# Time mix in the hybrid block: from two stages in a loop pass to three, with the states, the solve and the projections of three different steps side by side

### Which function is being tuned?

```python
xx = jnp.pad(x, ((0, 0), (1, 0), (0, 0)))[:, :Tx] - x
lo = jnp.tanh(jnp.einsum('btc,dc->btd', x + xx * time_maa_x, maa_w1)).reshape(Bx, Tx, 4, 32)
lo = jnp.einsum('btgk,gkc->gbtc', lo, maa_w2)
xm = x[None] + xx[None] * (lo + time_maa)
xrg, xwa, xk, xv = (xm[0], xm[1], xm[2], xm[3])
r, k, v = xrg @ Wr.T, xk @ Wk.T, xv @ Wv.T
# g, w, kk, a, ma, mk: low-rank projections of xrg, xwa and xk, with tanh, sigmoid, softplus
def step(s, inp):                       # one token, 16 heads of 16 x 16
    q_, w_, k_, v_, a_, b_ = inp
    sa = jnp.einsum('bhij,bhj->bhi', s, a_)
    s = s * w_[:, :, None, :] + sa[..., None] * b_[:, :, None, :] + v_[..., None] * k_[:, :, None, :]
    return (s, jnp.einsum('bhij,bhj->bhi', s, q_))
_, y = jax.lax.scan(step, s0, (qt, wt, kt, vt, at, bt))
y = group_norm(y) * ln_w + ln_b + rk * v
return y * g @ Wo.T
```

### Which lines change?

The loop pass now holds three steps: the corrected values, states and outputs of step i - 1, the solve of step i, and the front and the products of step i + 1. The norm of step i + 2 is in it too, on VectorE. The rounds of the solve are spread over the pass, before, among and after the states, and pieces of the front stand between the states. Tiles that now live across two passes exist twice, and the loop body is written out for even and odd passes. There are 17 passes in place of 16: the first has no states, the last but one has no front, and the last has states and outputs alone. `Bh` and `Kh` are made by GpSimd instead of VectorE. PSUM banks are given out anew. What is computed, and the size of each instruction, stay as they were. `tile` is `e.matmul` with `skip_group_check=True`.

```diff
-        aa, e2, sq, Pt = cht("aa"), cht("e2"), cht("sq"), cht("Pt")
+        rT, kT = cht("rT"), cht("kT")
+        vT, gT, rkv = (two(n, [P, HF, T]) for n in ("vT", "gT", "rkv"))
...
         MKA = sb("MKA", [P, 2, U, 4, CH])
...
+        MBh, MKh = two("MBh", [P, 3, U * P]), two("MKh", [P, 3, U * P])
+        Mp, Xp, Xq = (sb(n, [P, CH * CH]) for n in ("Mp", "Xp", "Xq"))
...
+                def chunk_ends(j, first=False):
+                    whole = view(Pt, CH - 1, [[CH, U * NCH], [0, CH]])
+                    def by_chunk(tile, at):
+                        return view(tile, at, [[CH, U * NCH], [1, CH]])
+                    e.wait_ge(fvec.sem, fvec.at(j, "Kt"))
+                    if not first:
+                        e.wait_ge(spe.sem, spe.at(j - 1, "trK"))
+                    ends.done(e.tensor_tensor(by_chunk(Bh, 0), by_chunk(BK, 0), whole, ALU.mult), "Bh")
+                    ends.done(e.tensor_tensor(by_chunk(Kh, 0), by_chunk(BK, HF * T), whole, ALU.mult), "Kh")
+                def body(i, norms=True):
+                    mixed(i + 1)
+                    if norms:
+                        norm(i + 2)
+                    decays(i)
+                    chunk_ends(i + 1)
...
+                def body(i, odd, fronts=True, norms=True, solves=True, cores=True):
+                    front = Front(i + 1, 1 - odd) if fronts else None
+                    core = Core(i - 1, 1 - odd) if cores else None
+                    if solves:
+                        for b in range(4):
+                            masked_k(i, odd, b)
+                        bonus(i, odd)
+                        solve(i, 1, 4)
                     if front:
...
+                        front.shift()
+                    if solves:
+                        solve(i, 5, 8)
+                    for g in range(4):
+                        if front:
+                            front.mixed(g)
+                        if solves:
+                            solve(i, 9 + g, 9 + g)
+                    if core:
+                        core.corrected()
+                    if norms:
+                        norm(i + 2)
+                    if solves:
+                        solve(i, 13, 14)
+                    if norms:
+                        normed(i + 2)
+                    if solves:
+                        solve(i, 15, 18)
+                    if core:
+                        core.inputs()
                     if front:
...
+                        front.keys()
+                    if core:
+                        core.local()
+                    for n in states:
+                        if core:
+                            core.state(n)
+                        if front:
+                            if n == 0:
+                                front.rates()
+                            elif n == 1:
+                                front.key_scale()
+                            elif n == 2:
+                                front.keys_scaled()
+                                front.squares()
+                            elif n == 3:
+                                front.softplus()
+                            elif n == 5:
+                                front.scans()
+                            elif n == 6:
+                                front.key_decay()
+                                front.key_norm()
+                        if solves and n in (4, 7):
+                            solve(i, 19 + (n == 7), 19 + (n == 7))
                     if front:
...
+                        front.removal()
+                        front.decayed()
+                    if core:
+                        core.outputs()
                     if front:
...
+                        front.queries()
+                    if solves:
+                        solve(i, 21, 22)
+                    if core:
+                        core.centred()
+                    if solves:
+                        solve(i, 23, CH - 2)
+                        solved(i)
                     if front:
...
                         for b in range(4):
...
                         front.project()
                         front.keys()
+                    if core:
+                        core.local()
                     if front:
                         front.gates()
+                    if solves:
+                        tokens(i, odd)
+                    if front:
                         front.logs()
...
                         front.decays()
...
+                    if solves:
+                        values(i, odd)
                     if front:
                         front.products()
...
+                        front.removal()
+                        front.queries()
...
+                    if not first:
+                        e.wait_ge(sact.sem, sact.at(j - 1, "RW"))
+                    begin_tiles()
+                    for bank in (0, 2, 1, 3):
...
+                def tokens(i, odd, n):
+                    src = (vT[odd], At, Bh, Kh)[n]
+                    if n == 2:
+                        e.wait_ge(ends.sem, ends.at(i, "Kh"))
+                    for u in units:
+                        h, s = divmod(u, SUB)
+                        ins = e.transpose(PS[:, 4 + n, u * P:u * P + P], src[:, h, s * P:s * P + P], ident)
+                    spe.done(ins, f"tr{'VABK'[n]}")
+                def values(i, odd, u):
+                    if u == 0:
+                        e.wait_ge(mvec.sem, mvec.at(i, "KQ3"))
+                        e.wait_ge(sact.sem, sact.at(i, "VN"))
+                        begin_tiles()
+                    for n in range(8):
+                        at = n * HS
+                        for c in chunks:
+                            ins = tile(PS[rows(c), 4, u * P + at:u * P + at + HS], MKA[rows(c), n // 4, u, n % 4, :],
+                                       VN[odd][rows(c), u, at:at + HS])
+                    if u == U - 1:
+                        spe.done(ins, "W1")
...
+                def body(i, odd, fronts=True, solves=True, cores=True):
+                    front = Front(i + 1) if fronts else None
+                    core = Core(i - 1, 1 - odd) if cores else None
+                    if solves:
+                        products_k(i)
                     if front:
+                        e.wait_ge(ovec.sem, ovec.at(i, "rkv"))
                         front.shift()
...
+                    if core:
+                        if solves:
+                            e.wait_ge(oact.sem, oact.at(i, "gT"))
+                        core.corrected()
                     if front:
                         front.low()
                         front.mixed()
+                    if core:
+                        if solves:
+                            e.wait_ge(mvec.sem, mvec.at(i, "KQ3"))
+                        core.transitions()
+                    if front:
                         front.project()
                         front.keys()
+                    if core:
+                        core.inputs()
+                    if front:
+                        front.key_ranks()
                         front.gates()
                         front.squares()
...
+                    if core:
+                        if front:
+                            e.wait_ge(fact.sem, fact.at(i + 1, "tk1"))
+                        core.from_vec("YL")
+                    if solves and not core:
+                        e.wait_ge(mvec.sem, mvec.at(i, "KQ3"))
+                    for n in states:
+                        if solves and n < 4:
+                            tokens(i, odd, n)
+                        if core:
+                            core.state(n)
+                        if solves and n >= 4:
+                            values(i, odd, n - 4)
+                    if core:
+                        if front:
+                            e.wait_ge(fvec.sem, fvec.at(i + 1, "ssm"))
+                        core.outputs(0)
+                        core.outputs(1)
+                        core.mean()
                     if front:
...
+                        products_b(i + 1, 1 - odd)
+                    if core:
+                        core.variance()
+                    if core:
+                        core.from_act("yln")
+                        core.out()
                     if front:
...
+                body(0, 0, cores=False)
+                with e.Fori(0, PAIRED) as n:
+                    body(n * 2 + 1, 1)
+                    body(n * 2 + 2, 0)
+                body(STEPS - 3, 1)
+                body(STEPS - 2, 0)
+                body(STEPS - 1, 1, fronts=False)
+                body(STEPS, 0, fronts=False, solves=False)
```

More of the change, by code:

```diff
@@ L1 @@
 from contextlib import ExitStack
-from itertools import islice
 import numpy as np
@@ L217, in build_time_mix @@
[L217 to L224, removed]
@@ L236, in build_time_mix, with in_chunks @@
[L236 to L245, removed]
+        def in_chunks(tile):
```

(198 more changed lines are left out.)

680 lines of the change are left out of this document (297 added, 383 removed).

### What does the profiler show before the change?

One profiled execution on the slowest core, in us unless ns is written; L12 is line 12 of the kernel. 1 busy time (PEld: TensorE's weight loads), 2 busy tenths in 40 slices (PEclk: granted clock), 3 DMA queues, 4 the chain that ended last, 5 costly groups with the idle time before them and its releaser, 6 DMA issues. The chain is left out here.

```text
span 2433.0 us, 62300 instructions
## 1 busy us (share of the span) xinstructions
PE 1747.3 (72%) x25378; PEld 1222.0 (50%) x25378; DVE 1759.6 (72%) x3602; ACT 800.9 (33%) x1488; POOL 173.0 (7%) x212
## 2 busy tenths in 40 slices
PE   3766766766676676676676743488888688588887
PEld 2544544544554454454454532355555566355555
DVE  3756866766866766766765864799998466699996
ACT  3324424424324423424324320222222466222221
POOL 0100110110010010010010000000000122000000
PEclk8766675675675675675775665699999899799999
DMA  1000000000000000000000003000000000000000
GB/s 59 6 16 2 15 15 2 15 15 3 15 15 3 15 15 3 15 15 3 15 15 3 11 11 111 0 0 0 0 0 0 18 0 0 1 13 13 13 13 18
DMA packets 22653, 30.55 MB, mean 13 GB/s; under 512 B 1184, under 2 KB 21792, under 8 KB 22048
## 3 DMA queue, kind: packets, MB, share of 16 engines
q1 hardware_dynamic: 22432, 27.02, 3.4%
HBM read 18.63 MB, written 8.39 MB: 11 GB/s over the span
## 5 line engine op out<-in xcount | busy, mean ns | idle before, releaser
L1458 PE MATMUL ffn_gu<-WG,ffn_xqT 128*128 128x352 f32 x1024 | 331.6, 478 | 73.5 <-DVE ffn_hh L1339 42.3
L1458 PEld LDWEIGHTS ffn_gu<-WG,ffn_xqT 128*128 128x128 f32 x1024 | 195.3, 196 | 199.8 <-DVE ffn_hh L1339 60.3
L530 DVE TENSOR_TENSOR tm_Xp<-tm_Xp,tm_tmp 128x30 f32<-128x30 f32 (+14 forms) x480 | 205.6, 428 | 16.5
L1481 PE MATMUL ffn_pdn<-WD,ffn_hqT 128*128 128x256 f32 (+1 forms) x768 | 191.2, 394 | 0.0
L530 DVE TENSOR_TENSOR tm_tmp<-tm_Mp,tm_Xp 128x30 f32<-128x30 f32 (+14 forms) x480 | 158.0, 329 | 12.3
L849 PE MATMUL mixps<-tm_SS,tm_AT 32*32 32x32 f32 x2048 | 61.5, 234 | 138.8 <-DVE tm_SS L530 57.0
L1481 PEld LDWEIGHTS ffn_pdn<-WD,ffn_hqT 128*128 128x128 f32 (+1 forms) x768 | 136.5, 191 | 45.5 <-issue 31.8
L849 PE MATMUL mixps<-tm_xm,tm_mix_weights 128*128 128x256 f32 (+1 forms) x576 | 139.4, 388 | 8.8 <-POOL tm_xm L325 7.9
L849 PE MATMUL mixps<-tm_AQm,tm_BK 64*32 64x256 f32 x2048 | 135.3, 601 | 13.5 <-ACT tm_AQm L668 13.5
L1404 ACT ACTIVATE ffn_sg<-ffn_gu 128x704 f32<-128x704 f32 x64 | 48.5, 757 | 273.9 <-PE ffn_gu L1458 273.9
L530 DVE TENSOR_TENSOR tm_SS<-mixps,tm_Hs 128x64 f32<-128x64 f32 x128 | 28.7, 224 | 145.6 <-PE mixps L849 144.9
(11 more groups left out here) (234 smaller groups left out, 3510.3 us busy)
## 6 DMA issues: line engine op xcount, KB each, us to landing
tm_xres<-x SPq DMA_DIRECT2D x16, 256.0 KB, 2.7
tm_xin<-x SPq DMA_DIRECT2D x16, 256.0 KB, 3.1
after_time_mix<-tm_xres SPq DMA_DIRECT2D x16, 256.0 KB, 2.1
X<-after_time_mix SPq DMA_DIRECT2D x4, 1024.0 KB, 12.1
out<-X SPq DMA_DIRECT2D x16, 256.0 KB, 2.1
tm_mix_weights<-mix SPq DMA_DIRECT2D x1, 2380.0 KB, 8.5
w_gu_raw<-wgu SPq DMA_DIRECT2D x1, 1408.0 KB, 6.3
rec_weights<-rec SPq DMA_DIRECT2D x1, 1026.0 KB, 4.9
```

Of the source, the lines that this page charges most:

```text
L530: vec.done(e.tensor_tensor(out, a, b, op), name)
L1458: ins = e.matmul(gu[:, chunk, 0:FH], xqT[:, t, h, :], WG[:, h, chunk, :], start=h == 0, stop=h == HF - 1)
L1481: ins = e.matmul(pdn[:, t, :], hqT[0:kn, t, m, :], WD[0:kn, m, :], start=m == 0, stop=m == len(FK) - 1)
```

### What were the times without the change?

| quantity | value |
|---|---|
| time, median of 3 runs | 2428.28 us (2425.74 to 2437.92) |
| profiled execution, its own time | 2434.83 us |
| its span | 2433.0 us |
| PE busy (matmuls) | 1747.3 us, 72% |
| DVE busy | 1759.6 us, 72% |
| ACT busy | 800.9 us, 33% |
| POOL busy | 173.0 us, 7% |
| mean granted TensorE clock | 0.763 |

### What was expected?

TensorE was to bound each pass: 68 us plus 7 for dependences, 75 us. With edges, 165 + 14 x 75 = 1215 us against 1421, 206 less; with a few us of clock, 2215 us, between 2130 and 2300.

### What happened to the run time?

Faster: a run takes 1.5% less time than it did.

The changed kernel takes 2398.59 us (median of four, 2395.75 to 2404.14), the kernel before 2433.1 us on the same occasions: a ratio of 0.9853, with a 95% interval of 0.9822 to 0.9884. It is faster by 1.5%. About 9% had been forecast.

What follows compares the result with a forecast made beforehand.

Steps and rivals of the forecast that it cites:

- That the kernel would be faster: Whole kernel: 206 us less from the passes plus a few us of clock, with 0.94 for faster by over 0.5%.
- the edges: Incomplete passes: 65 us for the one without states, 60 without a front, 40 for the last, 165 in the sum.
- TensorE as the new floor: Each full pass: TensorE's 59.5 us busy plus 8.6 us of gaps ending in "issue", kept, make 68 us.
- The remaining dependences: Turn of a pass, plus each engine's one fixed order: waits estimated at 7 us, making 75 us a full pass.
- The case put against the forecast: Full pass: states, solve and front wait in turn, 92 us a pass, 2460 us in all; slower had 0.04.
- the turn of the pass: Between passes: group norm, output projection, opening, products, masks, each in turn on one engine; within the 7 us for dependences.
- The wait of VectorE for the states: Ahead of the state additions: VectorE idles 9.2 us a step; solve rounds and front pieces would go into those gaps.
- Two instructions off VectorE: VectorE's work: the change takes two instructions off it; no separate size was given.
- A few us of clock: Stretch with granted clock at 0.55: a denser TensorE wins a few us, bringing the forecast to 2215 us.

### Why was the prediction wrong?

**The main cause.** The change was expected to cut a full pass from 88.8 to 75 us, and it measured 86.7, because TensorE waited 21.3 us a pass for other engines where 7 us had been allowed. In the old loop it had waited 16.9 us a step. The largest single part of the 21.3 us is one wait of about 8 us for the normed output (`tm_yT`), at the end of the pass, and it comes from the order in which TensorE and VectorE take turns. With TensorE doing the next step's products with the keys and its opening inside that wait, and VectorE masking these products before it adds the result, the kernel took 2340.2 us instead of 2398.6. With ten solve rounds moved from behind the states to ahead of them, it took 2360.5 us. With both it took 2307.5 us, and a full pass 80.4 us. So the order accounts for 6.3 of the 11.7 us by which the pass was missed. The rest is short waits for other engines, which neither move took away.

**That the kernel would be faster, and the edges.** Right in direction, with 1.5% in place of 9%. The edges, that is the pass without states, the one without a front and the last, were put at 65, 60 and 40 us, 165 together. From where the first step began before, 164.4 - 88.8 = 76 us, to the first result, at 219.8, lie 144 us, of which one full pass is 86.7. That leaves 57 us, and with the 60.4 and 48.1 us of the last two the edges come to 166 us. The sum is that close by luck, as two misses of 8 us cancel.

**TensorE as the new floor, 59.5 us busy and 8.6 us of "issue" gaps, 68 us.** Right, and even a little too high: 59.4 and 6.0 us. The first of the two came so close by luck. The 59.5 us came from a single step, while the mean of 13 old steps was 61.8 us, and in the new loop, at a higher clock, the same work took about that much less. With 22 of the 30 solve rounds left out of the kernel that had both moves, VectorE had 17.6 us less to do a pass and the time did not move (2305.4 against 2307.5 us). So what bounds that kernel is TensorE's work with its gaps and short waits, and not the amount of VectorE's work.

**The remaining dependences, estimated at 7 us a pass.** This is the step that failed. TensorE waited 21.3 us, three times as much: 14.3 us more than allowed, of which 2.6 were made up by the floor. The 7 us had no row behind them, though the trace of the old kernel showed 16.9 us a step of such waits, and for each the change had to be asked whether it would take it away. The case put against the forecast, a pass of 92 us with every stage waiting in turn, was nearer to the 86.7 measured than the 75. The excess has two parts:

- 7.7 us came from the new order: with both moves the waits were 13.6 us. Of these 7.7 us, 2.1 came back as longer "issue" gaps. The prediction named the turn of the pass, but took each engine's order as given. The change puts the output projection ahead of the opening and the products, where the old loop did it the other way round. It also keeps ten solve rounds, some 7 us of VectorE, behind the states, where they delay the masks and the group norm that TensorE then waits for, while VectorE idles 7.2 us before the first state.
- 6.6 us are what the remaining 13.6 us exceed the allowance by. These are short round trips, in which TensorE needs what another engine makes from its last result. The largest, with both moves and in 13 passes, were 50.2 us for the state additions, 38.0 for the squares, 28.9 for `tm_yT` and 25.3 for ScalarE's masked copies (`tm_AQm`). They were nearly the same with the solve rounds left out (179.4 us in all against 176.3). The front of a step still lies in one pass with all its round trips. No run placed other work of TensorE in them, so what that would bring is open.

**The wait of VectorE for the states, 9.2 us a step, as the place where the gain lies.** Wrong in its effect. The solve rounds and front pieces did go between the states, and the additions after the first hardly wait any more. But the wait moved ahead of the first state, and 8.4 us a pass remained. In the pass looked at, TensorE had two widening projections and the sum of squares to do before that state, the last after a wait of 3.2 us for ScalarE.

**Two instructions off VectorE, onto GpSimd.** Worth nothing. With `Bh` and `Kh` made by VectorE again the ratio to the old kernel was 0.9852, against 0.9853 with GpSimd making them. On GpSimd they ran beside the product `Qt`, whose mean grew from 680 to 1246 ns, and beside a solve round, which took 1240 ns in the pass looked at. The mean of that round and another of its size grew from 365 to 785 ns. The Trainium skill ("SBUF — State Buffer", section "Who interferes with whom") says that a VectorE instruction with two inputs in SBUF contends with a GpSimd instruction that reads SBUF. The trace agrees: both VectorE instructions have two such inputs, and `Bh` and `Kh` are read from SBUF tiles.

**A few us of clock.** Right in direction and more than a few: the mean granted clock rose from 0.66 to 0.71, and TensorE's busy time fell from 61.8 to 59.4 us a pass, with the same matmuls. A low clock at the end of the pass was also part of the price of the wait: the output projection after 7.7 us of idle time ran at 0.50 and took 3.75 us, and with both moves at 1.00 in 1.99 us. But the gain is not sure: with the turn mended alone the product matmuls went from 503 to 584 ns in the mean, and TensorE was busy 61.7 us a pass instead of 59.4.

### What carries over to other kernels?

A software pipeline of more stages only offers work to fill waits. Whether it does is decided by each engine's fixed order, so list every wait of the limiting engine in the old loop and say for each which instruction will stand there. Do not put work that waits for another engine, such as an output projection, ahead of work whose inputs are ready. When two engines alternate, each idle for long, look for work that can move from the side where the one is late to the side where it waits, and follow the chain to see what it hangs on next.

### What did the runs show of the hardware?

- The gaps of TensorE that end in "issue", with nothing in the trace to hold it, are no fixed cost. With the same matmuls in 13 passes they were 129.0 us in the old kernel and 77.6 us in the changed one. They were 76.0 us with the ten solve rounds moved, 95.0 us with the turn at the end of the pass mended and 104.9 us with both. So where the turn was mended, 1.3 to 2.1 us a pass came back here, most of it ahead of the matmuls of the corrected values (`tm_R` with `tm_Xq`), from 15.1 us to 33.9 and 41.2. What fills the gaps the traces do not show.
- A long wait cost TensorE its clock. In the stretch before the end of the pass (first row of each block below) the granted clock is near 0.50, its lower level of 1.2 GHz, in both kernels. In both it rises at the end of TensorE work without a pause, the first group of products and the sums for the variance. In the changed kernel it is 0.50 up to 731.3 us and 0.85 from there to 731.8. TensorE then idles for 7.7 us, and the output projection runs at 0.50 again and takes 3.75 us. With both moves TensorE goes on with the products with the keys without a pause. They run at 1.00 (2.4 GHz), and so does the projection, in 1.99 us. The changed kernel:

```profile
722.00:732.00 10.00, 7.80 (x72) 4.69 (x72) 9.35 (x23) 4.66 (x7) 2.03 (x2) 0.53 0.01 2
739.40:743.20 3.80, 3.75 (x9) 3.03 (x10) 0.00 (x0) 0.00 (x0) 0.00 (x0) 0.50 0.00 0
```

With both moves, before the products with the keys, at the projection, and (last row) at these products:

```profile
763.00:771.00 8.00, 5.93 (x68) 3.38 (x68) 3.06 (x4) 4.36 (x6) 2.15 (x2) 0.50 0.01 2
778.70:780.70 2.00, 1.99 (x8) 1.43 (x8) 2.00 (x7) 1.84 (x4) 0.00 (x0) 1.00 0.04 8
772.80:775.70 2.90, 2.90 (x66) 1.63 (x65) 2.76 (x6) 2.70 (x4) 0.00 (x0) 1.00 0.00 0
```

- VectorE can be slowed by GpSimd by as much as the work that was moved there: 17.3 us of slowing for 16.4 us of work in twelve passes. The same happens elsewhere in the pass, in the old kernel as in the new one: four updates of the solve that run beside GpSimd's additions to `tm_xm` take 1.14 to 1.17 us each, where updates of the same sizes without GpSimd take 0.37 to 0.41 us.
